# Inverse w and inverse h with 128 data columns as weights: 64x128 tiles in place of 64x64 tiles

### Which function is being tuned?

```python
def _spectral_conv(x, w):                      # M1 = M2 = 20 kept modes
    x_ft = jnp.fft.rfft2(x, norm='ortho')
    out = jnp.einsum('bixy,ioxy->boxy', x_ft[:, :, :M1, :M2], w.astype(x_ft.dtype))
    out_ft = jnp.zeros((B, w.shape[1], H, W // 2 + 1), dtype=x_ft.dtype)
    out_ft = out_ft.at[:, :, :M1, :M2].set(out)
    return jnp.fft.irfft2(out_ft, s=(H, W), norm='ortho')

for sw, cw, cb in ((sw0, cw0, cb0), (sw1, cw1, cb1), (sw2, cw2, cb2), (sw3, cw3, cb3)):
    x1 = _spectral_conv(x, sw)
    x2 = jnp.einsum('bchw,oc->bohw', x, cw) + cb[None, :, None, None]
    x = _gelu(x1 + x2)
...
```

### Which lines change?

Inverse w: the loop over the two images of the pair disappears. One product takes 128 columns of `yt` as weights (both images of one channel, 64 columns each, 40 of them data) and writes all 128 partitions of its PSUM bank. For that the turned modes lie in `yt` by channel, then image, with 64 columns for each, where the last 24 stay at the zeros of the start; `yt` takes 2048 columns, not 1280. Inverse h: the loop over `to` disappears. One product takes 128 columns of `z_buf` as weights, where two took 64 each, and writes 128 partitions. In both stages a tile is 64 rows by 128 columns (in inverse h 40 of the rows hold data), and two lie side by side.

```diff
-        yt = yt_buf[:, 0:1280]
+        yt = yt_buf[:, :]
...
                 for e in range(2):
-                    dst = yt[64 * e:64 * e + 64, 640 * b:640 * b + 640].rearrange("p (o v x) -> p o v x", v=2, x=KEPT)
-                    last = copy(dst[:, :, v].rearrange("p o (r x) -> p o r x", r=2),
+                    dst = yt[64 * e:64 * e + 64, :].rearrange("p (o b n) -> p b o n", b=2, n=64)[:, b]
+                    dst = dst[:, :, KEPT * v:KEPT * v + KEPT]
+                    last = copy(dst.rearrange("p o (r x) -> p o r x", r=2),
                                 src[:, 16 * e:16 * e + 16, :, 0:KEPT // 2])
...
                 for o in range(8):
                     for e in range(2):
-                        for b in range(2):
-                            c = 640 * b + 40 * (8 * half + o)
-                            last = mm(pe, SLOT[half][e][64 * b:64 * b + 40, o:o + 505:8], yt[64 * e:64 * e + 64, c:c + 40],
-                                      g_w[(l + 1) % 2][64 * e:64 * e + 64, 0:64], start=True, stop=True)
+                        c = 128 * (8 * half + o)
+                        last = mm(pe, SLOT[half][e][:, o:o + 505:8], yt[64 * e:64 * e + 64, c:c + 128],
+                                  g_w[(l + 1) % 2][64 * e:64 * e + 64, 0:64], start=True, stop=True)
...
                 for at in range(4):
-                    for to in range(0, 4, 2):
-                        for b in range(2):
-                            bank = half + 2 * ((b + phase) % 2)
-                            w, c = 16 * bank + 4 * at + to, 128 * at + 64 * b
-                            last = mm(pe, P_BANK[bank][32 * to:32 * to + 64, c:c + 64],
-                                      z_px[64 * b:64 * b + 40, 32 * w:32 * w + 64], g_h2[64 * b:64 * b + 40, :],
-                                      start=False, stop=True)
+                    for b in range(2):
+                        bank = half + 2 * ((b + phase) % 2)
+                        w, c = 16 * bank + 4 * at, 128 * at + 64 * b
+                        last = mm(pe, P_BANK[bank][:, c:c + 64], z_px[64 * b:64 * b + 40, 32 * w:32 * w + 128],
+                                  g_h2[64 * b:64 * b + 40, :], start=False, stop=True)
```

### What does the profiler show before the change?

The page is one execution under the profiler, slowest core; times in us unless marked ns, Lnnn a source line. Parts: engine busy times, 40 slices in busy tenths (PEclk is TensorE's granted clock), DMA queues, the critical chain, the costliest instruction groups (busy, mean ns, idle before and its releaser), DMA issues.

```text
span 1914.8 us, 152102 instructions
## 1 busy us (share of the span) xinstructions
PE 1698.5 (89%) x69122; PEld 1317.9 (69%) x69122; DVE 1082.3 (57%) x1709; ACT 1055.7 (55%) x1932; POOL 491.0 (26%) x661
## 2 busy tenths in 40 slices
PE   5799999997999989979998899799999995777695
PEld 5678878996788789968887899688865452333242
DVE  2556664554566645546665455466640006999658
ACT  1367774443677744436776354377777785333312
POOL 6133345001333430013335200133320001355100
PEclk8899998998999999999999999899999997999798
DMA  5545566665799966658999556399986560000000
GB/s 115 107 168 193 192 232 225 237 238 140 282 356 356 355 226 233 243 145 326 352 354 349 198 222 255 140 332 353 356 319 217 205 225 0 1 0 0 0 1 22
DMA packets 92570, 395.76 MB, mean 207 GB/s; under 512 B 29776, under 2 KB 46288, under 8 KB 46544
## 3 DMA queue, kind: packets, MB, share of 16 engines
q1 hardware_dynamic: 74064, 260.43, 39.7%
q10 hardware_dynamic: 18432, 134.23, 18.1%
HBM read 256.21 MB, written 138.41 MB: 206 GB/s over the span
## 4 chain that ended last, share of the span: by engine, by line
PE 77%; DVE 11%; issue 6%; DMA 2%; ACT 2%; POOL 0%; DVEq 0%; SPq 0%; POOLq 0%; ACTq 0%
PE ps_p L120 33%; PE ps_q L120 29%; PE ps_q L366 5%; DVE z_buf L959 4%; PE ps_q L529 3%; PE ps_p L529 3%; DMA xt_scratch<-px_buf 2%; DVE px_buf L956 2%; PE ps_p L871 1%; PE ps_p L833 1%; ACT px_buf L468 1%; PE ps_q L149 1%; DVE px_buf L1020 1%; DVE yt L377 0%; DVE px_buf L1010 0%
## 5 line engine op out<-in xcount | busy, mean ns | idle before, releaser
L344 POOL COPY t_in<-modes 128x200 f32 (+1 forms) x264 | 134.3, 541 | 988.5 <-PE ps_q L366 506.9
L399 DVE COPY z_buf<-ps_q 128x512 f32<-128x512 f32 x384 | 242.1, 684 | 222.1 <-PE ps_q L120 222.0
L377 DVE COPY yt<-ps_q 64x320 f32<-64x320 f32 x528 | 255.1, 483 | 96.0 <-PE ps_q L366 90.5
L120 PE MATMUL ps_q<-tabs,yt 64*40 64x64 f32 x16384 | 268.7, 222 | 27.2 <-issue 12.2
L468 ACT ACTIVATE px_buf<-ps_p 128x512 f32<-128x512 f32 x512 | 264.5, 603 | 38.2 <-PE ps_p L120 35.5
L120 PE MATMUL ps_p<-tabs,z_buf 40*64 40x64 f32 x16384 | 272.4, 221 | 9.8 <-issue 9.8
L377 ACT COPY yt<-ps_q 64x320 f32<-64x320 f32 x528 | 222.6, 422 | 103.8 <-PE ps_q L366 99.3
L120 PEld LDWEIGHTS ps_q<-tabs,yt 64*40 64x40 f32 x16384 | 252.4, 117 | 34.5 <-issue 34.5
L120 PEld LDWEIGHTS ps_p<-tabs,z_buf 40*64 40x64 f32 x16384 | 254.0, 135 | 19.1 <-issue 10.4
L366 PEld LDWEIGHTS ps_q<-tabs,t_in 64*128 64x128 f32 x2640 | 95.9, 140 | 123.0 <-issue 123.0
L120 PE MATMUL ps_p<-tabs,px_buf 64*64 64x40 f32 (+1 forms) x8448 | 138.3, 229 | 13.4 <-issue 13.4
(11 more groups left out here) (213 smaller groups left out, 2431.9 us busy)
## 6 DMA issues: line engine op xcount, KB each, us to landing
px_buf<-xt_scratch SPq DMA_DIRECT2D x182, 1024.0 KB, 6.0
xt_scratch<-px_buf ACTq DMA_DIRECT2D x128, 1024.0 KB, 4.8
z_buf<-xt_scratch SPq DMA_DIRECT2D x48, 1024.0 KB, 5.8
w_raw<-in_sw SPq DMA_DIRECT2D x16, 400.0 KB, 10.2
px_buf<-in_x SPq DMA_DIRECT2D x4, 768.0 KB, 9.0
xr_scratch<-z_buf SPq DMA_DIRECT2D x2, 768.0 KB, 7.9
xr_scratch<-g_b SPq DMA_DIRECT2D x2, 768.0 KB, 8.9
z_buf<-xr_scratch SPq DMA_DIRECT2D x64, 24.0 KB
```

What stands on the lines that cost most here:

```text
L120: return pe.matmul(*a, skip_group_check=True, **k)
L344: nc.gpsimd.tensor_copy(turned[:, 0, :, :, r], src[:, :, :, r]).then_inc(s["t_in_ready"], 1)
L377: last = copy(dst[:, :, v].rearrange("p o (r x) -> p o r x", r=2), src[:, 16 * e:16 * e + 16, :, 0:KEPT // 2])
L399: return copy(z_px.rearrange("p (w o) -> p w o", o=CH)[:, :, c:c + 8], SLOT[half][e].rearrange("p (w o) -> p w o", o=8))
```

### How fast was the old version?

| what | value |
|---|---|
| median of 3 runs | 1919.27 us |
| the profiled execution | 1916.59 us, its span 1914.8 us |
| mean granted TensorE clock | 0.955 of full speed |
| TensorE matmul busy | 1698.5 us, 89% of the span |
| TensorE weight loads busy | 1317.9 us, 69% |
| VectorE busy | 1082.3 us, 57% |
| ScalarE busy | 1055.7 us, 55% |
| GpSimd busy | 491.0 us, 26% |
| chain that ended last, share of TensorE | 77% |

### What was predicted before the run?

The prediction took TensorE's matmuls to bind in the fronts: inverse h +0.14 us and the first half of inverse w +0.11 us, +0.25 us over 128 turns, +32 us or about 1950 us; it predicted 1946 us, range 1888 to 1962 us.

### Faster or slower?

The kernel now needs 62.5% more time.

The changed kernel takes 3114.53 us (median of 4 runs, 3106.82 to 3138.04) against 1919.35 us, a ratio of 1.625 (95% interval 1.616 to 1.634). The forecast was 1946 us.

What follows compares the result with a forecast made beforehand.

Steps and rivals of the forecast that it cites:

- The path through a turn: Front: first half of inverse w, evictions, transposes, inverse h counted; second half of inverse w hidden; +0.25 us a turn.
- Two row tiles side by side instead of four quarters: Inverse w and h: 64 matmuls instead of 128 a stage, same columns moved, but only two tiles run at once.
- The copies in the new layout cost nothing: VectorE's copies of the turned modes keep their shape, only the write stride changes; counted as nothing.
- The pace of 32 ns a matmul: Both inverse stages: pace from transposes; inverse h +0.14 us, first half of inverse w +0.11 us a turn.
- The pace of before read as the limit of streaming alone: Inverse stages: streaming alone paces products; old quarters at 13.9 ns imply at most 27.8 ns for halves.
- the strongest way to the faster side: Inverse stages at 26.5 ns a matmul: gain 0.27 us a turn, 35 us, ending at 1885 us; chance of faster 0.37.

### Why was the prediction wrong?

The forecast was 1946 us, 27 us over the kernel before; measured were 3114 us, 1195 over it.

**The main cause.** In the changed kernel TensorE waits for its weight loads, and the clock that it is granted falls. Two matmuls side by side with 128 weight columns took 113 to 115 ns at the full clock, whether they streamed 64 columns or 128; with 64 weight columns they took 61 ns. At half clock the pair took 213 ns with 128 weight columns and 178 ns with 104. In these runs a tile's pace was the greater of its load and its streaming, and the load grows with the weight columns. Before, a tile loaded 40 or 64 columns and streamed 64, four tiles side by side, and the load was hidden. After, it loads 128 to stream the same 64, two side by side. This cost 366 us at the full clock. On top of it the granted clock of the fronts fell from 0.97 to between 0.50 and 0.59, and this cost the other 823 us: when each product was given twice the columns to stream and nothing else, the clock stood at 0.99 and the kernel took 2274 us instead of 3114 us.

**The path through a turn** (first half of inverse w, VectorE's evictions, the transposes, inverse h, with the second half of inverse w hidden behind the evictions): this step failed too, and it was wrong for the kernel before already. In the turn that it was read from, the chain of work that ended last holds only TensorE (start us, us, what):

```profile
602.36 1.80 PE ps_q L120 x127
604.17 0.01 issue
604.17 1.15 PE ps_p L120 x32
605.33 0.77 PE ps_q L366 x20
606.10 2.03 PE ps_p L120 x128
```

Both halves of inverse w and the convolution kept TensorE busy until the transposes; VectorE's third eviction ended at nearly the same time (605.22), but by the code the first ten transposes don't wait for it, and in the next turn they start at 611.28, before it ends at 611.33. So all of inverse w counted. At the forecast's own pace that makes 0.25 + 0.14 = 0.39 us a turn in place of 0.25, 50 us in place of 32, about 1969 us: above the stated range, and still far from 3114. After the change TensorE was busy for all but 0.4 us of the 1985 us of the fronts.

**Two row tiles side by side instead of four quarters**: this fits the runs. A matmul with 128 weight columns came every 57 ns at the full clock, and its load takes about 106 ns (below), so two loads ran at once.

**The copies in the new layout cost nothing**: right, 483 ns before and after.

**The pace of 32 ns a matmul, taken from transposes with the same 64x128 tile and the same 64 streamed columns**: this is the step of the sum that failed. Measured were 57 ns at the full clock and 107 ns at half. The forecast judged two operations alike by their shapes, but a product of this kernel doesn't load its weights like a transpose. The kernel before had the rows that tell them apart. These are its weight loads (mean ns of one behind the comma):

```profile
L120 PEld LDWEIGHTS ps_p<-tabs,z_buf 40*64 40x64 f32 x16384 | 254.0, 135 | 19.1 <-issue 10.4
L120 PEld LDWEIGHTS ps_q<-tabs,yt 64*40 64x40 f32 x16384 | 252.4, 117 | 34.5 <-issue 34.5
...
L366 PEld LDWEIGHTS ps_q<-tabs,t_in 64*128 64x128 f32 x2640 | 95.9, 140 | 123.0 <-issue 123.0
```

From 40 to 64 columns a product's load grows by 18 ns; from 64 to a transpose's 128 columns it grows by 5 ns. On the line of the first two, 128 columns come to 135 + 64 x 18/24 = 183 ns. The changed kernel with 128 streamed columns in place of 64, nearly all at the full clock, measured it in inverse h:

```profile
L121 PEld LDWEIGHTS ps_p<-tabs,z_buf 40*128 40x128 f32 x8192 | 470.4, 188 | 0.0
```

188 - 135 = 53 ns for 64 columns is 0.83 ns a column, two cycles of 2.4 GHz, and 106 ns for 128 columns: all but a few ns of the measured pace. The Trainium skill, page TensorE: Matmul & The Clock Gate, section LDWEIGHTS, puts a load at the number of weight columns over 1.2, in ns, whatever the rows: an estimate of 107 ns for 128 columns and 53 ns for 64. The traces agree for products at the full clock. They do not for transposes, whose 20 matmuls of 128 weight columns take 0.84 us, 64 ns a pair, nor at half clock, where 128 columns take 213 ns. The Trainium skill, page TensorE: Matmul & The Clock Gate, section Terms, has a transpose mode that is four times as fast for float32; the traces here show transposes faster than products, 64 ns against 113 to 115 ns a pair, which is 1.8 times.

**The pace of before read as the limit of streaming alone** (the strongest way to the faster side: 26.5 ns and 1885 us): it failed for the same reason. Inverse h's old quarters were near both limits at once, with 64 columns loaded and 64 streamed; inverse w's, with 40 loaded, were held by streaming. Halving the number of tiles side by side halves the loads that run at once, and doubling the columns doubles each.

**The clock** was in no term of the sum; the forecast left it at the 0.97 of the fronts without a reason given. This was the larger omission: 823 of 1189 us in the fronts. It could hardly be read from before: the back's products there load 64 columns to stream 40, and such a stretch of the back (550 to 640 us with only inverse w changed) ran at a granted clock of 1.00. With the correct pace and an unchanged clock the forecast would have been about 2340 us, an estimate: two stages of 3.68 us (inverse h alone changed) in place of 1.99 and 2.10 us add 3.27 us a turn, 419 us in 128 turns. The run whose clock held took 2274 us; the old fronts held 31 us in which TensorE was idle (796 us, 765 busy), which can be part of the 64 us between them.

What the runs show of the clock is that twice the streamed columns at the same loads bring it back. What took it is not shown. The inverse products alone don't tell: in the changed kernel they ran at both levels within one turn. This is TensorE in layer 1's front by stage (inverse h; inverse w; the convolution; the next inverse h; behind the busy time and count the granted clock, the DMA share and GB/s):

```profile
886.45:890.19 3.74, 3.74 (x68) 0.95 0.82 280
890.19:897.14 6.95, 6.95 (x68) 0.50 0.37 151
897.14:899.08 1.94, 1.94 (x34) 0.50 0.00 0
900.20:903.91 3.71, 3.71 (x68) 0.96 0.82 283
```

Inverse h and inverse w both load 128 columns to stream 64, and TensorE was busy through all of it.

**The range** of 1888 to 1962 us spanned two paces, 26.5 and 32 ns, both too fast.

What stays open: why the clock fell, and why in one layer or stage and not in another with the same inverse products. With only inverse w changed, layer 0 ran at 0.50 and layer 3 at 0.98 (443 and 253 us). The two differ in the convolution's rows (3 against 32), in their DMA traffic and in what ran before them; none of these was tried.

### What carries over to other kernels?

Count the time of a small float32 product twice, once by the columns that it loads and once by the columns that it streams, and take the greater; then multiply by the products that follow each other on one tile. These runs bear this out for 40 to 128 weight columns and 64 and 128 streamed ones. Fewer, wider products don't help when the wide side is the weights. Take the price of a load from rows of products, not from transposes. Before leaving a stage out as hidden, look whether it is in the chain of work that ended last. When a change makes loads the limit, the granted clock may fall as well and cost more than the loads: look at the clock of each stage before explaining a long one.

### What did the runs show of the hardware that was not expected?

- Streaming zeros made the kernel faster. Twice the streamed columns at the same weights: 2274 us instead of 3114 us, with the clock at 0.99 instead of 0.50 to 0.59 in the fronts.
- TensorE was 94% busy by its matmul records in the slowest kernel, at a mean clock of 0.685: in the fronts it was busy all the time and its clock was 0.50 to 0.59. A busy matmul row does not mean the full clock.
- Leaving 24 zero columns out of the weights (104 instead of 128) in one of two stages gave over 300 us: 0.83 of the time in that stage at the same clock, and more time at the full clock in the other layers' fronts (0.57 to 0.70 in layers 1 to 3, instead of 0.55 to 0.59).
- The granted clock can take one value for a whole layer's front and nearly the other for the next: with only inverse w changed, 0.50 in layer 0's and 0.96, 0.89 and 0.98 in the other three. It can also change within each turn: in layer 1's front of the changed kernel it was 0.95 in inverse h (3.74 us) and 0.50 in inverse w (6.95 us).
